# Where one correction of the keys stands in VectorE's order, and a half projection placed around a group of transposes, in a cross-attention and gated mixing kernel

**Trace summary.** How to read it: one execution, slowest core, us unless ns; L and a number is a source line. 1 busy time by engine, 2 the same in 40 slices (tenths; PEclk the granted TensorE clock), 3 DMA queues, 4 the chain that set the end, 5 groups by cost and what they waited for, 6 DMA issues and landing times.

```text
span 390.0 us, 6227 instructions; the slowest of 8 cores (384.7 to 390.0 us)
## 1 busy us (share of the span) xinstructions
PE 371.7 (95%) x1974; PEld 317.1 (81%) x1974; DVE 276.9 (71%) x683; ACT 234.5 (60%) x559; POOL 157.6 (40%) x218
## 2 busy tenths in 40 slices
PE   5799999999999999999999999899968999999996
PEld 4577887999989998888888988678856887888885
DVE  4586867877797777465479876758738993869724
ACT  4444467888888886545488877975635442652520
POOL 1342234265545653403244465493716635142000
PEclk9899999999999999999999999999998999999999
DMA  7954533445664465312346548544395201001102
GB/s 174 322 148 108 137 87 79 116 113 153 168 179 123 113 177 163 87 49 55 82 103 167 143 105 265 166 123 121 84 246 125 86 2 27 0 2 54 55 0 108
DMA packets 31007, 44.97 MB, mean 115 GB/s; under 512 B 4224, under 2 KB 12160, under 8 KB 30976
## 3 DMA queue, kind: packets, MB, share of 16 engines
q1 hardware_dynamic: 30976, 44.58, 42.0%
HBM read 21.76 MB, written 6.03 MB: 71 GB/s over the span
## 4 chain that ended last, share of the span: by engine, by line
PE 69%; DVE 10%; DMA 7%; ACT 5%; issue 4%; POOL 2%; SPq 1%; DVEq 0%; ACTq 0%; POOLq 0%
PE job L555 17%; PE job L569 8%; PE score L649 7%; PE out L624 7%; PE out L649 7%; PE tr L601 7%; PE job L641 5%; PE score L587 4%; PE score L590 4%; DMA heads_raw<-heads 2%; DMA first_stage<-wv 2%; PE out L569 2%; DMA heads<-out_sb 2%; DVE mixed L1010 2%; ACT probs L782 1%
## 5 line engine op out<-in xcount | busy, mean ns | idle before, releaser
L1138 POOL TENSOR_SCALAR probs<-probs,inv_sums 128x256 f32<-128x256 f32 (+1 forms) x128 | 67.4, 539 | 122.1 <-DVE inv_sums L948 122.1
L782 ACT ACTIVATE probs<-probs,neg_max 128x256 f32<-128x256 f32 (+1 forms) x128 | 70.8, 558 | 19.4 <-DVE neg_max L941 19.1
L954 DVE TENSOR_TENSOR pT<-tr,pT 128x512 fp32r<-128x512 f32 (+1 forms) x96 | 53.0, 594 | 11.8 <-ACT pT L794 10.4
L941 DVE CUSTOM_DVE_ANT_0 probs<-score,band 128x256 f32<-128x256 f32 (+1 forms) x128 | 57.0, 481 | 2.8 <-PE score L590 1.8
L555 PE MATMUL job<-ctxT,wqk 128*128 128x512 f32 x192 | 53.3, 414 | 2.1 <-ACT ctxT L768 1.1
L794 ACT ACTIVATE pT<-tr 128x512 fp32r<-128x512 f32 (+1 forms) x96 | 45.2, 520 | 16.1 <-PE tr L601 16.0
L555 PE MATMUL job<-xT,wqk 128*128 128x512 f32 x180 | 47.2, 399 | 0.0
L601 PE MATMUL tr<-ident,probs 128*128 128x128 f32 x320 | 43.7, 274 | 2.4 <-DVE pT L954 1.6
L624 PE MATMUL out<-pT,v 128*128 128x256 f32 (+3 forms) x256 | 42.4, 308 | 0.8 <-issue 0.8
L555 PEld LDWEIGHTS job<-ctxT,wqk 128*128 128x128 f32 x192 | 34.4, 193 | 9.6 <-ACT ctxT L768 1.8
L601 PEld LDWEIGHTS tr<-ident,probs 128*128 128x128 f32 x320 | 36.7, 140 | 6.2 <-DVE pT L954 2.8
(11 more groups left out here) (130 smaller groups left out, 623.8 us busy)
## 6 DMA issues: line engine op xcount, KB each, us to landing
k_twice<-k_hi SPq DMA_DIRECT2D x64, 128.0 KB, 3.0
q_stack<-q_parts SPq DMA_DIRECT2D x64, 128.0 KB, 2.3
heads<-out_sb SPq DMA_DIRECT2D x15, 256.0 KB, 3.5
ring<-wk SPq DMA_DIRECT2D x9, 256.0 KB, 3.3
ring<-wq SPq DMA_DIRECT2D x9, 256.0 KB, 2.9
x<-x SPq DMA_DIRECT2D x8, 256.0 KB, 7.5
ring<-wo SPq DMA_DIRECT2D x8, 256.0 KB, 2.9
heads_raw<-heads SPq DMA_DIRECT2D x4, 512.0 KB, 5.6
```

Of the source, the lines that this page charges most:

```text
L782: act.activation(probs[:, h, score_span(i)], probs[:, h, score_span(i)], ACT.Exp, bias=neg_max[:, c:c + 1], scale=-1.0, accum_out=sums[:, ...
L941: nc.vector.tensor_tensor_reduce(out=probs[:, h, score_span(i)], in0=score_ps[h][:, 0:n], in1=band[:, at_key:at_key + n], scale=-(HEAD ** ...
L954: dve.tensor_tensor(pT[:, h, LO, first:first + n, :], tr_ps[h][:, 0:n * P].rearrange("p (n m) -> p n m", m=P), pT[:, h, HI, first:first + ...
L1138: pool.tensor_scalar(probs[:, h, score_span(i)], probs[:, h, score_span(i)], inv_sums[:, c:c + 1], 1.0, ALU.mult, ALU.mult).then_inc(norme ...
```

**Starting point.**

| | before |
|---|---|
| time, median of 3 runs | 393.39 us (392.04 to 393.64) |
| profiled execution, its own time | 392.01 us |
| its span on the slowest core (core 3) | 390.0 us |
| spans of cores 0 to 7, us | 384.7, 388.0, 388.4, 390.0, 385.1, 388.2, 389.8, 386.2 |
| their mean granted clock | 1.0, 1.0, 0.991, 0.991, 1.0, 1.0, 0.991, 0.996 |
| PE busy | 371.7 us (95%) |
| DVE busy | 276.9 us (71%) |
| ACT busy | 234.5 us (60%) |
| POOL busy | 157.6 us (40%) |

**Reference program.**

```python
def attention(query, key, value, Wq, Wk, Wv, Wo):      # 16 heads of 64, sequence 512
    q, k, v = query @ Wq, key @ Wk, value @ Wv         # split into heads
    scores = einsum('bhqd,bhkd->bhqk', q, k) / sqrt(64)
    scores = where(abs(i - j) > 128, -inf, scores)     # a band of 128 on both sides
    return (softmax(scores) @ v) @ Wo

def ffn(x, W_r, W_k, W_v, mu_r, mu_k):
    x_prev = x shifted by one position
    xr, xk = mu_r * x + (1 - mu_r) * x_prev, mu_k * x + (1 - mu_k) * x_prev
    return sigmoid(xr @ W_r.T) * (square(relu(xk @ W_k.T)) @ W_v.T)

x = x + tanh(g_xattn) * attention(layernorm(x), ctx, ctx, ...)
x = x + tanh(g_ffn) * ffn(layernorm(x), ...)
```

**Modification.** Two edits to the order of the work; no instruction is added or left out. In LO_AFTER the delay of a k projection's low part until after the next mask now holds from step 1 on, where it held from step 2 on. It moves one unit: the low part of the k projection for step 2 stands behind the mask of tile 1 of step 1 in place of ahead of it. In the closing step the first half of the projection of tile 3 (12 matmuls) is split: 6 matmuls ahead of the last transposes, 6 behind them.

```diff
-    return ([turn[0], ("proj", 0, 2, 1), turn[1]] + early + [("proj", 0, 3, 0), turn[2], ("norm", 0, 0), ("norm", 0, 1),
-            value[0], value[1], ("heads", 1, 0), ("proj", 0, 3, 1), ("heads", 1, 1)] + late)
+    return ([turn[0], ("proj", 0, 2, 1), turn[1]] + early + [("proj", 0, 3, "first"), turn[2], ("proj", 0, 3, "second"),
+            ("norm", 0, 0), ("norm", 0, 1), value[0], value[1], ("heads", 1, 0), ("proj", 0, 3, 1), ("heads", 1, 1)] + late)
...
+SHARES = {None: range(PAIRS), 0: range(PAIRS // 2), 1: range(PAIRS // 2, PAIRS),
+          "first": range(PAIRS // 4), "second": range(PAIRS // 4, PAIRS // 2)}
...
     ends = [n for n, u in enumerate(PLAN) if u[0] == "job" and u[2] != 0]
+    first_of = {"k": len(PARTS_OF_PLAN[0])}
     start = sum(len(part) for part in PARTS_OF_PLAN[:2])
...
-        after.setdefault(nearest if n >= start and before_next else n, []).append(PLAN[n][1])
+        after.setdefault(nearest if n >= first_of.get(PLAN[n][1][0], start) and before_next else n, []).append(PLAN[n][1])
...
             def project_out(b, t, half=None):
-                if half != 1:
+                if half in (None, 0, "first"):
...
-                for e in {None: range(PAIRS), 0: range(PAIRS // 2), 1: range(PAIRS // 2, PAIRS)}[half]:
+                for e in SHARES[half]:
...
-                if half != 0:
+                if half in (None, 1):
                     last.then_inc(proj_full, 1)
...
-                elif kind == "proj" and what[2] != 0:
+                elif kind == "proj" and what[2] == 1:
                     residual(*what[:2])
                     statistics(*what[:2])
```

More of the change, by code:

```diff
@@ L1169, in _ @@
                     ln_rstd(*what, ln_step, rstd_ready)
-                elif kind == "proj" and what[2] != 0 and what[1] > 0:
+                elif kind == "proj" and what[2] == 1 and what[1] > 0:
                     ln_rstd(0, what[1] - 1, ln_step2, rstd_ready2)
```

**Effect.** About level: a run takes 0.34% less time than it did.

| | before | after |
|---|---|---|
| time, median of 22 runs each | 393.44 us | 391.89 us |
| ratio of the two, 95% interval | | 0.9966 (0.9952 to 0.9981) |
| profiled execution, its own time | 392.01 us | 392.7 us |
| its span on the slowest core | 390.0 us (core 3) | 390.6 us (core 2) |
| spans of cores 0 to 7, us | as above | 389.2, 382.5, 390.6, 384.9, 389.4, 386.7, 388.4, 385.2 |

The kernel is 0.34% faster, 1.3 us with an interval of 0.7 to 1.9 us. One of the 22 executions before, 433.0 us, and one of the 12 with the first part alone, 432.4 us, ran in a slower state with one die at a lower granted clock, and the ratios leave them out. The profiled execution after is an unlucky one, 0.8 us above the median of its kernel, so its span says nothing about the change; what a stage takes in it does.

The account below looks back on a forecast made before the run. TensorE was taken to bound the kernel from step 1 to the last scores. 393.4 - 0.7 (step 1) + 0.0 (closing step) = 392.7 us, less 0.1 us for the clock: 392.6 us, between 391.1 and 393.8 us.

Parts of the forecast that it names:

- the stall of step 1: Step 1, tile 1: TensorE idles 0.72 us for a late mask; mask first removes it, later work comes 0.72 us earlier.
- The way to a slower time that the prediction feared: Wait for heads: memory sets their return, 0.7 us lost, product's store 0.4 us later, clock falls, 1.5 us; slower chance 0.04.
- 0.4 us of delay for the product with v: Closing step: product starts at 284.5 us against 284.11; the 3.63 us wait for heads swallows it, worth nothing at the end.
- The two waits at the transposes: Closing step: with 6 matmuls ahead, TensorE waits about 1.0 us in two pieces for VectorE, where 0.76 us stayed idle.
- a drop of the clock: Behind the wait for heads: 0.57 clock cost core 3 about 1.7 us; a 0.4 us shorter gap may avoid it, 0.1 us.
- 395.3 us: Time of the strongest slower way: gain lost in the wait for heads, 0.4 us later store, 1.5 us of clock.

Follow-up runs that it names:

- the first part alone: Against the kernel before: only the low part of k for step 2 moved behind the mask in step 1, closing step unchanged; 392.49 us, ratio 0.9980.
- the second part alone: Against the kernel before: only the half projection of the closing step split in two, low part of k still ahead of the mask; 393.26 us, ratio 1.0020.

**Why the prediction was right, and which of its terms were not.**

**What caused the gain.** VectorE used to write the low part of a k projection, 1.39 us, ahead of a mask that TensorE was waiting for in step 1. Moving it behind the mask makes step 1 last 12.13 us in place of 13.12 us on the mean of eight cores, the same on each. With this move alone the step takes 12.14 us, and the kernel 0.9980 of its time before (0.9957 to 1.0004), against 0.9966 (0.9952 to 0.9981) with both edits. That interval just touches no gain, but the mean span of the eight cores is 0.6 us shorter with it (0.3 to 1.0), and 0.8 us (0.4 to 1.2) with both. With the parting of the half projection alone the ratio was 1.0020 (0.9994 to 1.0046), and the step takes 13.12 us as before. So the move of the low part is the cause. The 1.0 us of step 1 lies inside the 0.7 to 1.9 us of the whole; whether the further 0.3 us up to the 1.3 us in the middle is anything but spread was not settled.

**That the stall of step 1 goes and nothing behind takes it up** was predicted, and it held. The ten steps that follow take 146.91 us against 146.88 us. The reverse test shows the same: with the low part of k ahead of the mask in steps 1 to 14, steps 2 to 14 got 9.1 us longer together and the time grew by 8.7 us (7.0 to 10.4). The prediction also said that TensorE hardly ever waits from step 1 to the last scores; it left out a wait in step 13, 1.88 us on core 2. That wait did not swallow the gain: the step takes 15.1 us in the mean before and 15.2 us after. In the reverse test it did take up the one stall put into its own step. The way to a slower time that the prediction feared, memory setting the instant at which the heads return so that the gain is lost in that wait, did not come about: ScalarE's first work on the loaded heads starts 11.1 us after the second group of transposes of the closing step before, and 11.0 us after the change, so the loads came earlier together with TensorE's work.

**The size of the stall was the term that missed.** The prediction took 0.72 us, the idle time in brackets at the next scores. The step gained 0.99 us. The bracket holds only the time in which no matmul ran. These are the two scores and the matmuls between them, before on core 3 and after on core 2, with the weight load (PEld) of the second scores:

```profile
60.88 0.52 PE L587 MATMUL score<-k_twice,q_stack 128*128 128x384 f32 x2
...
61.96 1.63 PE L555 MATMUL job<-xT,wqk 128*128 128x512 f32 x6
...
64.31 0.30 PEld L587 LDWEIGHTS score<-k_twice,q_stack 128*128 128x128 f32 x2 [1.15 <-DVE neg_max L941]
64.31 0.62 PE L587 MATMUL score<-k_twice,q_stack 128*128 128x384 f32 x2 [0.72 <-DVE neg_max L941]
```

```profile
59.72 0.51 PE L591 MATMUL score<-k_twice,q_stack 128*128 128x384 f32 x2
...
60.78 1.64 PE L559 MATMUL job<-xT,wqk 128*128 128x512 f32 x6
...
62.03 0.42 PEld L591 LDWEIGHTS score<-k_twice,q_stack 128*128 128x128 f32 x2
62.26 0.51 PE L591 MATMUL score<-k_twice,q_stack 128*128 128x384 f32 x2
```

From one scores to the next it was 64.31 - 60.88 = 3.43 us, and it is 62.26 - 59.72 = 2.54 us: 0.89 us less. Of this 0.72 us are the idle time. Another 0.16 us are an overlap that a stall destroys: without it the scores start at 62.26 us, before the matmuls ahead of them end at 60.78 + 1.64 = 62.42 us. The last 0.1 us is in the second scores, which took 0.62 us behind the stall and take 0.51 us without it. The weight load has its part in this order: without the stall it starts 0.23 us before its matmul, under the work in front of it, and behind the stall both start together. The Trainium skill, page "TensorE: Matmul & The Clock Gate", section "The mechanism", says that a weight load which goes to the background weight buffer is pulled ahead of matmuls still in flight; the trace agrees in that the load starts at 62.03 us under matmuls that end at 62.42 us. How much of the 0.27 us is the price of this load, and how much the start of matmuls after a pause, is not shown.

**In the closing step** the prediction had 0.4 us of delay for the product with v, and nothing at the end since a wait for heads coming back from memory swallows it. The delay is 0.1 us: 5.11 us from the second group of transposes in place of 5.00, the same on every core to 0.01 us. The two waits at the transposes were taken as 1.0 us and came to 0.42 and 0.16 us. That a delay here does not reach the end held, and for the stated reason: with all 12 matmuls of the half projection behind the transposes the product with v started 1.4 to 2.9 us later than in the changed kernel, the wait for heads shrank from 2.3 to 0.35 us, and the time was 391.74 us against 391.89. Part of that balance is the clock, which was full behind the wait on all eight cores there and on six of eight after the change. The chain of work that ended last shows the same thing for the changed kernel, core 2 (start and duration in us): it goes past the last transposes and the product with v by way of memory.

```profile
279.11 3.73 DMA heads<-out_sb
282.86 7.97 DMA heads_raw<-heads
293.38 7.54 PE job L645 x21
```

The store of the heads starts at 279.11 us, before the last transposes, so what follows in the closing step cannot hold it up.

**The clock.** The prediction allowed 0.1 us for a drop of the clock that a shorter gap would avoid. No such gain showed: the mean granted clock of all cores over the same executions as the mean spans was 0.9941 before and 0.9938 after. The gap behind the closing step, the wait for heads, is 2.40 us in the mean before and 2.30 us after, and the slow projection behind it still comes on some cores: two of eight in the profile after (5.49 and 4.43 us in place of 3.0), four of eight before, and two to five of eight in the profiles with the first part alone, the second part alone and the stalls put in. A clock that falls on more cores, and with it 395.3 us, did not come about either.

**The sum.** Forecast were 392.6 us and 0.8 us of gain; 391.89 us and, by the ratio, 1.3 us were measured. Direction, cause and range held. The term of step 1 was too small, 0.72 where 0.99 us was right, and the 0.1 us for the clock, which did not show, hid a part of that in the sum; the rest is within the interval.

**What to carry to other kernels.**

In an engine's fixed order, work that nobody waits for yet does not belong ahead of work on which the bounding engine stalls; a correction of 1.39 us moved behind a mask gave 1.0 us here, and the same correction in front of a mask cost under 0.1 us where 2.9 us of other matmuls stood between the two scores. Read a stall from the distance between the instructions on both sides and not from its idle time alone: here 0.72 us idle were 0.99 us lost. Before polishing a stage, look whether a wait for memory closes it, and how long that wait is: here a product delayed by 1.4 to 2.9 us left the time unchanged, since 2.3 us of wait stood behind it. And when the time of the slowest core is too noisy to settle 1 us, cut every core's timeline at the same instruction, and average the spans of all cores.

**What the runs showed of the hardware.**

The granted clock behind a gap is not fixed by the gap's length. With the low part of k moved and the closing step left as before, two cores of one execution had nearly the same wait for heads. First core 1, its projection behind the wait and its engines by stretch:

```profile
292.72 5.49 PE L645 MATMUL job<-wo_first_parts,heads_parts 128*128 128x512 f32 x12 [3.42 <-DVE heads_parts L977]
```

```profile
294.00:298.00 4.00, 4.00 (x10) 3.04 (x10) 3.82 (x10) 1.73 (x4) 4.00 (x4) 0.50 0.57 140
```

And core 3, the same two views:

```profile
292.91 2.99 PE L645 MATMUL job<-wo_first_parts,heads_parts 128*128 128x512 f32 x12 [3.67 <-DVE heads_parts L977]
```

```profile
294.00:298.00 4.00, 4.00 (x19) 3.30 (x18) 3.82 (x10) 1.58 (x4) 4.00 (x4) 1.00 0.33 105
```

Core 1 ran at 0.50, the 1.2 GHz level, and lost 2.5 us on 12 matmuls. Core 3 had the longer wait, 3.67 us, and stayed at 1.00, the 2.4 GHz level. And with all 12 matmuls of the half projection behind the last transposes of the closing step a stall of only 1.81 us was followed by the lower level on five cores and by the full one on three. The Trainium skill, page "TensorE: Matmul & The Clock Gate", section "What's actually happening", has the monitor run freely of the kernel, so that the instant at which the clock changes depends on when the matmuls begin. Two cores with nearly the same wait and different clocks fit that, but no run here shows that it is the reason. A gap of this kind is a risk of 1.3 to 2.5 us per core, and in each profile that was taken here the slowest core was one that had it.
